# Attention probabilities turned by a transposing DMA instead of TensorE products, in a four-layer graph network on one core

## The chip, the core and the metric

The kernel runs on one core of a Trainium2 chip. The metric is device time in microseconds (us); lower is better. The core has a matrix engine (TensorE, PE in the rows; its weight loads are PEld), VectorE (DVE), ScalarE (ACT), GpSimd (POOL), SyncE (SP), whose instructions here only issue transfers and wait, and 16 DMA engines that carry the transfers. TensorE writes its results to PSUM; the other data lie in SBUF.

## The reference, cut to what matters

Sixteen graphs of 512 nodes with 256 features pass through four layers, each on relu(layernorm(x)) and added to x. The third layer, where the change lies, is attention with 8 heads of 32 features, whose scores are multiplied by the graph's weights:

```python
def _L2_gnn_ref(x, adj_matrix, bond_matrix, Wq, bq, Wk, bk, Wv, bv, Wo, bo, seq_len):
    ...
    q, k, v = (proj(Wq, bq), proj(Wk, bk), proj(Wv, bv))
    scores = jnp.einsum('bhqd,bhkd->bhqk', q, k) * SCALE
    mask = (adj_matrix + bond_matrix)[:, None, :, :]
    scores = scores * mask
    attn = jax.nn.softmax(scores, axis=-1)
    ctx = jnp.einsum('bhqk,bhkd->bhqd', attn, v)
...
h = jnp.maximum(_layernorm(x, axis=-1), 0.0)
x = x + _L2_gnn_ref(h, adj, adj, ...)
```

The others are a mean aggregation (layer 0), two hypergraph convolutions with a layer norm between them (layer 1) and a normalised graph convolution with tanh (layer 3).

## The kernel before

All 16 graphs (batches) are worked one after another as a software pipeline. Per batch there is a front (layers 0 and 1, PSUM banks `front`), a back (projections and attention scores, PSUM banks `back`) and a late part (PSUM banks `turned`, the output projection and layer 3). Most products are made in two or three passes of a high and a low part (`_hi`, `_lo`), so that they keep float32 accuracy.

Attention is 32 units per batch, a head by 128 query rows each. A unit goes through these steps:

- `scores` on TensorE: products of queries and keys into a `back` bank, for two units at once;
- `scores` on VectorE: multiplies by the graph's weights `adj_b`, takes the row maximum, writes `masked[:, t % 3]` in SBUF (L973). Three slots are in use in turn;
- `scores` on ScalarE: negates the maximum (L1119) and takes the exponential in place (L1121);
- `probs_turn` on TensorE: four 128x128 transposes by a product with the identity, into a `turned` bank (L683);
- `probs` on ScalarE: copies the bank, scaled, to `probsT_hi` in float16 (L1128);
- `probs` on VectorE: the remainder of the bank minus that copy, to `probsT_lo` in float16 (L979);
- `context` on TensorE: eight products with the values into a `mixed` bank (L700);
- after every fourth unit `weigh` on VectorE sums the parts and divides by the row sums (L988, L990, L997).

Semaphores guard each buffer: a unit of VectorE's `scores` may overwrite its `masked` slot when the transposes of the unit three before are done, and the two `turned` banks and the two `probsT` slots alternate in the same way.

What sets the order on each engine is a table written out by hand, `WHEN`: for each engine and stage the rank at which each of its steps stands. `in_order` adds `b * period` to the rank, with the number of steps per batch as the period, and sorts; an engine then works its list strictly in order, and whatever stands behind a waiting step waits too. So the front of the next batch is interleaved with the attention of the present one. SyncE has its own list of loads (`load_x`, `load_adjT`, `load_edge_w`, `load_adj`, `load_adj_b`) and the store of the result. `load_adj_b` brings the 1 MB of weights that VectorE's `scores` multiply by. The first step of attention also needs the split of the values, `value_parts`, which goes from VectorE (L961) to GpSimd (L1243) and back (L955). GpSimd also makes the small layer norm terms (L1189 to L1197) and adds residuals on whole tiles (`base1`, L1210 to L1221; `base2`, L1234).

## Time and profile before

| what | value |
|---|---|
| time, median of 2 runs | 2121.97 us (2121.18 to 2122.75) |
| the profiled execution's own time | 2122.55 us |
| its span, first to last instruction | 2120.8 us |
| busy: PE, PEld | 1800.3 us (85%), 1502.4 us (71%) |
| busy: DVE, ACT, POOL | 1623.9 us (77%), 1296.8 us (61%), 484.0 us (23%) |
| mean granted TensorE clock | 0.94 of full speed |
| DMA | 77.55 MB, mean 37 GB/s |

Busy time is the union of an engine's instruction spans. Matmuls are pipelined, so a group's busy time is far less than its count times the mean duration of one; what a group costs is its busy time. An idle time in the rows is put down to what ended it.

### The profile page before, as it was taken

To read this page: it belongs to the slowest core of one execution; us is meant where nothing else is said; L and a number is where in the kernel's file an instruction comes from. 1 tells how busy PE (TensorE), PEld (TensorE's weight loads), DVE (VectorE), ACT (ScalarE), POOL (GpSimd) and SP (SyncE) were. 2 spreads that over 40 slices of the span, in tenths; PEclk is the share of its full clock that TensorE was granted. 3 is DMA by queue.
4 is the path that set the end of the run, shared out by engine and by line. 5 is a ranking of instruction groups with operands and counts; after the bars stand their busy time and mean duration, and the time that the engine had idled before them with its cause. 6 is when DMAs were issued, how large, how long until landed. Compare 5 with 4: busy or idle time off the path is not lost. (4 is left out here: it accounts for less than half of the span.)

```text
span 2120.8 us, 40024 instructions
## 1 busy us (share of the span) xinstructions
PE 1800.3 (85%) x14352; PEld 1502.4 (71%) x14352; DVE 1623.9 (77%) x4347; ACT 1296.8 (61%) x3089; POOL 484.0 (23%) x539
## 2 busy tenths in 40 slices
PE   2679898898989989898998989899898989988875
PEld 2567777777777777777776777777777777776754
DVE  4358788887878887787888878778887878878574
ACT  1238566674757657476665847666584766747463
POOL 0222140222204032230403223040221304022110
PEclk8889999999999999999999999999999999999988
DMA  4010110101011010101101010110101011010000
GB/s 134 30 46 31 46 41 30 37 20 55 31 46 41 13 45 29 56 31 46 41 2 55 32 55 31 45 41 2 55 31 56 31 46 46 2 40 2 31 1 10
DMA packets 49507, 77.55 MB, mean 37 GB/s; under 512 B 3104, under 2 KB 22304, under 8 KB 49312
## 3 DMA queue, kind: packets, MB, share of 16 engines
q1 hardware_dynamic: 49312, 74.99, 10.6%
q8 instruction: 117, 1.92, 0.4%
q14 instruction: 78, 0.64, 0.1%
HBM read 66.59 MB, written 8.39 MB: 35 GB/s over the span
## 5 line engine op out<-in xcount | busy, mean ns | idle before, releaser
L1128 ACT ACTIVATE probsT_hi<-turned 128x512 f16<-128x512 f32 x512 | 300.9, 591 | 195.4 <-PE turned L683 149.5
L979 DVE SCALAR_TENSOR_TENSOR probsT_lo<-turned,probsT_hi 128x512 f16<-128x512 f32 x512 | 347.0, 686 | 92.6 <-ACT probsT_hi L1128 91.7
L973 DVE CUSTOM_DVE_ANT_0 masked<-back,adj_b 128x512 f32<-128x512 f32 x512 | 341.1, 687 | 71.1 <-PE back L674 41.9
L1121 ACT ACTIVATE masked<-masked,minus_top 128x512 f32<-128x512 f32 x512 | 370.1, 723 | 16.6
L683 PE MATMUL turned<-ident,masked 128*128 128x128 f32 x2048 | 328.9, 286 | 27.7 <-ACT masked L1121 15.8
L683 PEld LDWEIGHTS turned<-ident,masked 128*128 128x128 f32 x2048 | 229.4, 145 | 82.5 <-issue 47.7
L700 PE MATMUL mixed<-v_parts,probsT_hi 128*128 128x96 bf16 x2048 | 236.6, 211 | 28.5 <-DVE probsT_lo L979 20.2
L700 PEld LDWEIGHTS mixed<-v_parts,probsT_hi 128*128 128x128 f16 x2048 | 181.8, 100 | 93.3 <-issue 41.9
L700 PE MATMUL mixed<-v_parts,probsT_lo 128*128 128x96 bf16 x2048 | 234.4, 210 | 0.0
L1189 POOL TENSOR_TENSOR norm_var<-norm_mv,eps 128x4 f32<-128x4 f32 x64 | 13.0, 204 | 819.7 <-DVE norm_mv L785 814.7
L700 PEld LDWEIGHTS mixed<-v_parts,probsT_lo 128*128 128x128 f16 x2048 | 186.1, 100 | 2.8
L674 PE MATMUL back<-g_hi,bT_hi 32*128 32x512 f32 x512 | 129.1, 496 | 45.9 <-DVE top L973 44.4
L525 PE MATMUL front<-w_hi,fT_hi 128*128 128x512 f32 (+1 forms) x384 | 145.9, 380 | 4.5 <-DVE fT_lo L792 3.0
L536 PE MATMUL front<-fT_hi,H 128*128 128x256 f32 x512 | 132.7, 297 | 12.6 <-POOL fT_lo L1202 9.7
L1062 ACT ACTIVATE fT_hi<-front 128x512 fp32r<-128x512 f32 x96 | 56.6, 591 | 136.8 <-PE front L518 97.9
L526 PE MATMUL front<-w_lo,fT_hi 128*128 128x512 f32 (+1 forms) x384 | 137.5, 358 | 0.0
L527 PE MATMUL front<-w_hi,fT_lo 128*128 128x512 f32 (+1 forms) x384 | 137.3, 358 | 0.0
L1119 ACT ACTIVATE minus_top<-top 128x1 f32<-128x1 f32 x512 | 99.4, 194 | 57.3 <-DVE top L973 54.1
L536 PE MATMUL front<-fT_lo,H 128*128 128x256 f32 x512 | 127.1, 286 | 0.0
L674 PEld LDWEIGHTS back<-g_hi,bT_hi 32*128 32x128 f32 x512 | 49.8, 183 | 101.8 <-issue 77.5
L575 PE MATMUL front<-proj,adjT_f 128*128 128x257 f32 x512 | 121.2, 384 | 0.8 <-ACT proj L1073 0.8
L518 PE MATMUL turned<-ident,work 128*128 128x128 f32 x128 | 31.5, 428 | 97.7 <-ACT work L1056 97.7
(183 smaller groups left out, 4831.1 us busy)
## 6 DMA issues: line engine op xcount, KB each, us to landing
adjT_f<-in_adjT SPq DMA_DIRECT2D x16, 1024.0 KB, 5.4
adj_f<-in_adj SPq DMA_DIRECT2D x64, 256.0 KB, 4.3
adj_b<-in_adj SPq DMA_DIRECT2D x16, 1024.0 KB, 6.9
x<-in_x SPq DMA_DIRECT2D x16, 512.0 KB, 4.1
out_x<-x SPq DMA_DIRECT2D x16, 512.0 KB, 2.9
edge_w<-in_adj SPq DMA_DIRECT2D x16, 256.0 KB, 5.7
x<-in_w0T SPq DMA_DIRECT2D x2, 256.0 KB, 2.8
work<-in_w1T SPq DMA_DIRECT2D x1, 512.0 KB, 5.8
```

The source lines that it names most:

```text
L525: nc.tensor.matmul(dst, lh, rh, start=(i == 0), stop=False)
L526: nc.tensor.matmul(dst, lh, rl, start=False, stop=False)
L527: last = nc.tensor.matmul(dst, ll, rh, start=False, stop=(i == n - 1))
L536: last = nc.tensor.matmul(dst, l, rr, start=(i == 0 and k == 0), stop=(i == n - 1 and k == 1))
L575: last = nc.tensor.matmul(front.tile(u)[:, 0:D + 1], adjT_f[:, k, cols(t)], proj[:, k, D:2 * D + 1], start=(k == 0), stop=(k == NTILE - 1))
L674: last = nc.tensor.matmul(back.tile(B_SCORES + t)[:], q[0][rows, mt, cols(qt)], k[1][rows, mt, :], start=(i == 0), stop=(i == 2))
L683: last = nc.tensor.transpose(turned.tile(t)[:, cols(k)], masked[:, t % SLOTS, cols(k)], ident[:])
L700: last = nc.tensor.matmul(dst, part[:, t % 2, cols(k)], v, start=(k == 0 and part is probsT_hi), stop=(k == NTILE - 1 and part is probsT_lo))
L973: back.drain(nv.tensor_tensor_reduce(out=masked[:, t % SLOTS], in0=back.tile(u)[:], in1=adj_b[:, unit_of(t)[2]], scale=1.0, scalar=-3e38, ...
L979: turned.drain(nv.scalar_tensor_tensor(probsT_lo[:, t % 2], turned.tile(t)[:], PROB_SCALE, probsT_hi[:, t % 2], ALU.mult, ALU.subtract), t)
L1121: act(masked[:, t % SLOTS], masked[:, t % SLOTS], ACT.Exp, bias=minus_top[:, t:t + 1], accum_out=prob_sum[:, t:t + 1]).then_inc(exp_done.s ...
L1128: act(probsT_hi[:, t % 2], turned.tile(t)[:], ACT.Copy, scale=PROB_SCALE).then_inc(probsT_upper.semaphore, 1)
```

## The change

The probabilities are no longer transposed on TensorE from float32. ScalarE copies the exponentials, still in row form, scaled, to the upper half of `prob_rows` in float16 (`probs`), VectorE writes the remainder to the lower half (`probs`), and then SyncE issues one transposing DMA per unit (`turn_probs`): 128 partitions by 1024 float16, as eight blocks of 128x128, from `prob_rows` to `probsT`, both in SBUF. TensorE's `context` reads `probsT`. `prob_rows` and `probsT` have three slots each, counted through all batches. A `masked` slot is now free when VectorE's `probs` of the unit three before is done. ScalarE's `probs` waits for the DMA of the unit three before, and the DMA waits for VectorE's `probs` of its own unit and for the `context` of the unit three before. The `turned` banks keep only the late part. Two constants of the start move to other buffers. All the numbers of `WHEN` are new.

```diff
--- before.py
+++ after.py
@@ -86,113 +86,113 @@
...
-        "probs": [4, 6, 8, 11, 14, 17, 20, 21, 24, 27, 29, 32, 36, 38, 40, 43, 46, 52, 54, 57, 62, 63, 68, 70, 75,
-            77, 82, 84, 88, 93, 95, 98],
...
+        "turn_probs": [0, 2, 3, 4, 5, 7, 8, 9, 10, 11, 12, 13, 14, 15, 16, 17, 18, 19, 20, 21, 22, 23, 24, 25, 27,
+            28, 29, 30, 31, 33, 34, 35],
+        "store": [39],
...
@@ -212,8 +212,8 @@
 F_USES = 28
 B_TURN2, B_QUERIES, B_KEYS, B_VALUES, B_SCORES = 0, 2, 4, 6, 8
 B_USES = B_SCORES + NT
-T_PROBS, T_TURN_CTX, T_OUTPUT2, T_TURN3, T_PROJECT3, T_AGG3 = 0, NT, NT + 2, NT + 4, NT + 6, NT + 8
-T_USES = NT + 10
+T_TURN_CTX, T_OUTPUT2, T_TURN3, T_PROJECT3, T_AGG3 = 0, 2, 4, 6, 8
+T_USES = 10
 
 
 def gnn_stack(nc, x, adj, adjT, w0T, w1T, b1, gamma_cols, beta_cols, w2T, b2, wqT, bq_cols,
@@ -272,9 +272,7 @@
 
 
         x1s = sb("x1", [P, 2, NTILE, D])
-        adj_f = sb("adj_f", [P, 2, N])
         adjT_f = sb("adjT_f", [P, NTILE, N])
-        edge_w = sb("edge_w", [P, N])
         h01 = sb("h01", [P, NTILE, D])
         proj = sb("proj", [P, NTILE, 2 * D + 2])
         r = proj[:, :, 0:DH]
@@ -292,6 +290,7 @@
         fT_hi, fT_lo = sb("fT_hi", [P, DT, N], F32R), sb("fT_lo", [P, DT, N], F32R)
         m_hi, m_lo = sb("m_hi", [P, NTILE, D], F32R), sb("m_lo", [P, NTILE, D], F32R)
         split_hi, split_lo = view(fT_hi, NTILE, D), view(fT_lo, NTILE, D)
+        adj_f, edge_w = sb("adj_f", [P, 2, N]), sb("edge_w", [P, N])
         rT_hi = [fT_hi[:, 0], fT_hi[:, 1], view(m_hi, DT, N)[:, 0], view(m_hi, DT, N)[:, 1]]
         rT_lo = [fT_lo[:, 0], fT_lo[:, 1], view(m_lo, DT, N)[:, 0], view(m_lo, DT, N)[:, 1]]
 
@@ -309,12 +308,13 @@
         qk_lo = [bT_lo, view(g_lo, DT, N)]
         x3 = sb("x3", [P, NTILE, D])
         v_parts = sb("v_parts", [P, NTILE, HEADS, PARTS, HD], BF16)
-        SLOTS = 3
+        SLOTS, ROW_SLOTS, TURNED_SLOTS = 3, 3, 3
         masked = sb("masked", [P, SLOTS, N])
+        prob_rows = sb("prob_rows", [P, ROW_SLOTS, 2, N], F16)
+        probsT = sb("probsT", [P, TURNED_SLOTS, 2, N], F16)
         top, minus_top = sb("top", [P, NT]), sb("minus_top", [P, NT])
         prob_sum = sb("prob_sum", [P, NT])
         prob_inv = sb("prob_inv", [P, NT])
-        probsT_hi, probsT_lo = sb("probsT_hi", [P, 2, N], F16), sb("probsT_lo", [P, 2, N], F16)
 
 
         def part_of(tensor, at, a, b):
@@ -324,8 +324,8 @@
         raw = dict(w0=part_of(x3, 0, DT, 2 * D), w1=part_of(work, 0, DT, DH), w2=part_of(ctx_n, 0, HT, D),
                    wq=part_of(adj_b, 0, DT, D), wk=part_of(adj_b, 2 * D, DT, D), wv=part_of(adj_b, 4 * D, DT, D),
                    wo=part_of(adj_b, 6 * D, DT, D), w3=part_of(x2, 0, DT, D))
-        mean_w = part_of(masked, HT * D, 1, P)[:, 0]
-        w2g = part_of(masked, 0, HT, D)
+        mean_w = proj[:, 0, 0:P]
+        w2g = part_of(h01, 0, HT, D)
 
 
         loaded = sem("loaded")
@@ -382,7 +382,8 @@
         AT_copied, AT_done, gcn_scale_done = signal("AT_copied"), signal("AT_done", NTILE), signal("gcn_scale_done")
         v_part1, v_rest1, v_part2, v_part3 = (signal(n) for n in ("v_part1", "v_rest1", "v_part2", "v_part3"))
         neg_done, exp_done = signal("neg_done", NT), signal("exp_done", NT)
-        probsT_upper = signal("probsT_upper", NT)
+        probs_upper, probs_lower = signal("probs_upper", NT), signal("probs_lower", NT)
+        probs_turned = [sem(f"probs_turned{i}") for i in range(TURNED_SLOTS)]
         context_done = signal("context_done", NT)
         prob_inv_done, ctx_done = signal("prob_inv_done", HEADS), signal("ctx_done", HEADS)
         base2_done = signal("base2_done")
@@ -439,6 +440,10 @@
         def pair(g):
             return slice(2 * g, 2 * g + 2)
 
+        def wait_turned(eng, unit):
+
+            eng.wait_ge(probs_turned[unit % TURNED_SLOTS], (unit // TURNED_SLOTS + 1) * DMA)
+
         def halves(tile):
             return tile[:].rearrange("p (t c) -> p t c", c=D)
 
@@ -499,13 +504,23 @@
                         back.wait_drained(sp, b - 1, B_SCORES + t)
                 sp.dma_start(adj_b[:], adj_v[b]).then_inc(adj_b_loaded.semaphore, DMA)
 
+            def turn_probs(b, t):
+
+                unit = b * NT + t
+                wait(sp, probs_lower, b, t + 1)
+                if unit >= TURNED_SLOTS:
+                    sp.wait_ge(context_done.semaphore, unit - TURNED_SLOTS + 1)
+                sp.dma_start(probsT[:, unit % TURNED_SLOTS].rearrange("p c (k q) -> p (c k) q", q=P),
+                             prob_rows[:, unit % ROW_SLOTS].rearrange("p c n -> p (c n)"),
+                             transpose=True).then_inc(probs_turned[unit % TURNED_SLOTS], DMA)
+
             def store(b, _):
                 wait(sp, result_done, b, 2)
                 sp.dma_start(out_v[b], x3[:]).then_inc(stored.semaphore, DMA)
 
             program(sp, "sync", {"load_x": load_x, "load_adjT": load_adjT,
                                  "load_edge_w": load_edge_w, "load_adj": load_adj,
-                                 "load_adj_b": load_adj_b,  "store": store})
+                                 "load_adj_b": load_adj_b,  "turn_probs": turn_probs, "store": store})
             wait(sp, stored, B - 1, DMA)
 
 
@@ -676,13 +691,6 @@
                         if i == 2:
                             back.fill(last, B_SCORES + t)
 
-            def probs_turn(b, t):
-                wait(pe, exp_done, b, t + 1)
-                turned.wait_free(pe, b, t)
-                for k in range(NTILE):
-                    last = nc.tensor.transpose(turned.tile(t)[:, cols(k)], masked[:, t % SLOTS, cols(k)], ident[:])
-                turned.fill(last, t)
-
             def context(b, t):
                 if t == 0:
                     wait(pe, v_part1, b, 1)
@@ -690,16 +698,17 @@
                     wait(pe, v_part3, b, 1)
                 if t % 4 == 0:
                     mixed.wait_free(pe, b, t // 4)
-                turned.wait_drained(pe, b, t)
+                unit = b * NT + t
+                wait_turned(pe, unit)
                 q, row = t % 4 // 2, t % 2
                 dst = mixed.tile(t // 4)[:, 2 * q * PARTS * HD:2 * (q + 1) * PARTS * HD].rearrange(
                     "p (c h d) -> p h c d", c=PARTS, h=2)[:, row]
                 for k in range(NTILE):
                     v = v_parts[:, k, head_of(t)]
-                    for part in (probsT_hi, probsT_lo):
-                        last = nc.tensor.matmul(dst, part[:, t % 2, cols(k)], v,
-                                                start=(k == 0 and part is probsT_hi),
-                                                stop=(k == NTILE - 1 and part is probsT_lo))
+                    for part in range(2):
+                        last = nc.tensor.matmul(dst, probsT[:, unit % TURNED_SLOTS, part, cols(k)], v,
+                                                start=(k == 0 and part == 0),
+                                                stop=(k == NTILE - 1 and part == 1))
                 last.then_inc(context_done.semaphore, 1)
 
             def turn_ctx(b, t):
@@ -736,7 +745,7 @@
                 "queries": lambda b, t: project_qk(b, B_QUERIES + t, "wq", t),
                 "keys": lambda b, t: project_qk(b, B_KEYS + t, "wk", t),
                 "values": values,
-                "scores": scores, "probs": probs_turn, "context": context,
+                "scores": scores, "context": context,
                 "turn_ctx": turn_ctx, "output2": output2,
                 "turn3": turn3, "project3": project3, "aggregate3": aggregate3,
             })
@@ -966,18 +975,21 @@
                 u = B_SCORES + t
                 if t == 0:
                     wait(ve, adj_b_loaded, b, DMA)
-                if t >= SLOTS:
-                    turned.wait_filled(ve, b, t - SLOTS)
+                unit = b * NT + t
+                if unit >= SLOTS:
+                    ve.wait_ge(probs_lower.semaphore, unit - SLOTS + 1)
                 back.wait_filled(ve, b, u)
                 ve.sem_inc(passed, 1)
-                back.drain(nv.tensor_tensor_reduce(out=masked[:, t % SLOTS], in0=back.tile(u)[:],
+                back.drain(nv.tensor_tensor_reduce(out=masked[:, unit % SLOTS], in0=back.tile(u)[:],
                                                    in1=adj_b[:, unit_of(t)[2]], scale=1.0, scalar=-3e38, op0=ALU.mult,
                                                    op1=ALU.max, accum_out=top[:, t:t + 1]), u)
 
             def probs(b, t):
-                wait(ve, probsT_upper, b, t + 1)
-                turned.drain(nv.scalar_tensor_tensor(probsT_lo[:, t % 2], turned.tile(t)[:], PROB_SCALE,
-                                                     probsT_hi[:, t % 2], ALU.mult, ALU.subtract), t)
+                unit = b * NT + t
+                rows = prob_rows[:, unit % ROW_SLOTS]
+                wait(ve, probs_upper, b, t + 1)
+                nv.scalar_tensor_tensor(rows[:, 1], masked[:, unit % SLOTS], PROB_SCALE, rows[:, 0],
+                                        ALU.mult, ALU.subtract).then_inc(probs_lower.semaphore, 1)
 
             def weigh(b, h):
 
@@ -1118,15 +1130,17 @@
                 back.wait_drained(ac, b, B_SCORES + t)
                 act(minus_top[:, t:t + 1], top[:, t:t + 1], ACT.Copy, scale=-1.0).then_inc(neg_done.semaphore, 1)
                 wait(ac, neg_done, b, t + 1)
-                act(masked[:, t % SLOTS], masked[:, t % SLOTS], ACT.Exp, bias=minus_top[:, t:t + 1],
+                unit = b * NT + t
+                act(masked[:, unit % SLOTS], masked[:, unit % SLOTS], ACT.Exp, bias=minus_top[:, t:t + 1],
                     accum_out=prob_sum[:, t:t + 1]).then_inc(exp_done.semaphore, 1)
 
             def probs(b, t):
-                if not (isinstance(b, int) and b == 0 and t < 2):
-                    wait(ac, context_done, b, max(t - 1, 0))
-                turned.wait_filled(ac, b, t)
-                act(probsT_hi[:, t % 2], turned.tile(t)[:], ACT.Copy, scale=PROB_SCALE).then_inc(
-                    probsT_upper.semaphore, 1)
+                unit = b * NT + t
+                wait(ac, exp_done, b, t + 1)
+                if unit >= ROW_SLOTS:
+                    wait_turned(ac, unit - ROW_SLOTS)
+                act(prob_rows[:, unit % ROW_SLOTS, 0], masked[:, unit % SLOTS], ACT.Copy, scale=PROB_SCALE).then_inc(
+                    probs_upper.semaphore, 1)
 
             def project3(b, g):
                 wait(ac, gcn_scale_done, b, 1)
```

The new order at three places. On SyncE, one batch's worth of its list, before:

```order
L500 DMA adj_b<-in_adj 128x4x512
L492 DMA adj_f<-in_adj 128x512
L504 DMA out_x<-x 128x4x256
L481 DMA adjT_f<-in_adjT 128x4x512
L485 DMA edge_w<-in_adj 128x512
L492 DMA adj_f<-in_adj 128x512
L474 DMA x<-in_x 128x4x256
L492 DMA adj_f<-in_adj 128x512 x2
```

and now, from the store of one batch to the store of the next:

```order
L519 DMA out_x<-x 128x4x256
L505 DMA adj_b<-in_adj 128x4x512
L513 DMA_TRANSPOSE probsT<-prob_rows 128x8x128
L490 DMA edge_w<-in_adj 128x512
L513 DMA_TRANSPOSE probsT<-prob_rows 128x8x128 x4
L497 DMA adj_f<-in_adj 128x512
L513 DMA_TRANSPOSE probsT<-prob_rows 128x8x128 x19
L486 DMA adjT_f<-in_adjT 128x4x512
L513 DMA_TRANSPOSE probsT<-prob_rows 128x8x128 x5
L497 DMA adj_f<-in_adj 128x512
L513 DMA_TRANSPOSE probsT<-prob_rows 128x8x128 x3
L479 DMA x<-in_x 128x4x256
```

The load of `adj_b` for a batch stood ahead of the store of the batch before it and now stands behind it; the 1 MB load of `adjT_f` for a later batch stands between the 24th and the 25th transposing DMA.

On VectorE, where the attention of a batch begins (`v_parts` is the split of the values, `HTr` a mask of the next batch's front), before:

```order
L934 TENSOR_TENSOR AT<-AT,ident 128x128 x4
L950 TENSOR_TENSOR ctx_n<-back,bv_rows 128x512 x2
L961 CAST v_parts<-ctx_n 128x32x32
L850 TENSOR_SCALAR HTr,edge_size<-adjT_f 128x512
L955 CAST v_parts<-ctx_n 128x32x32
L850 TENSOR_SCALAR HTr,edge_size<-adjT_f 128x512 x2
L973 ISA masked,top<-back,adj_b 128x512
```

and now:

```order
L943 TENSOR_TENSOR AT<-AT,ident 128x128 x4
L959 TENSOR_TENSOR ctx_n<-back,bv_rows 128x512 x2
L970 CAST v_parts<-ctx_n 128x32x32
L964 CAST v_parts<-ctx_n 128x32x32
L983 ISA masked,top<-back,adj_b 128x512
```

Three of the four masks `HTr` moved from ahead of the first masked scores to behind them.

On VectorE, where the attention of a batch ends (`ctx_n<-mixed` is `weigh`), before:

```order
L973 ISA masked,top<-back,adj_b 128x512
L973 ISA top 128x1
L979 SCALAR_TENSOR_TENSOR probsT_lo<-turned,probsT_hi 128x512
L988 TENSOR_REDUCE ctx_n<-mixed 128x2x64
L990 RECIPROCAL prob_inv<-prob_sum 128x4
L997 TENSOR_TENSOR ctx_n<-ctx_n,prob_inv 128x2x64
L979 SCALAR_TENSOR_TENSOR probsT_lo<-turned,probsT_hi 128x512 x2
L793 SCALAR_TENSOR_TENSOR m_lo<-front,edge_inv,m_hi 128x256 x2
L988 TENSOR_REDUCE ctx_n<-mixed 128x2x64
```

and now:

```order
L991 SCALAR_TENSOR_TENSOR prob_rows<-masked,prob_rows 128x512
L1000 TENSOR_REDUCE ctx_n<-mixed 128x2x64
L1002 RECIPROCAL prob_inv<-prob_sum 128x4
L1009 TENSOR_TENSOR ctx_n<-ctx_n,prob_inv 128x2x64
L991 SCALAR_TENSOR_TENSOR prob_rows<-masked,prob_rows 128x512
L1000 TENSOR_REDUCE ctx_n<-mixed 128x2x64
L1002 RECIPROCAL prob_inv<-prob_sum 128x4
L1009 TENSOR_TENSOR ctx_n<-ctx_n,prob_inv 128x2x64
L802 SCALAR_TENSOR_TENSOR fT_lo<-front,norm_r_rstd,fT_hi 128x256 x4
L1000 TENSOR_REDUCE ctx_n<-mixed 128x2x64
```

Between the last remainder of the batch and its last `weigh` there now stand another `weigh` and four pieces of front work, where two pieces stood before.

## Rows read from the trace of the kernel before

**Rows 1.** The profile's page: span, and busy time of each engine.

```profile
span 2120.8 us, 40024 instructions
...
PE 1800.3 (85%) x14352; PEld 1502.4 (71%) x14352; DVE 1623.9 (77%) x4347; ACT 1296.8 (61%) x3089; POOL 484.0 (23%) x539
```

**Rows 2.** Busy time by stretch: one batch's attention, the rest of its interval; the last attention.

```profile
core 0: us, PE busy (x) PEld busy (x) DVE busy (x) ACT busy (x) POOL busy (x), PEclk, DMA share, GB/s
1021.40:1105.30 83.90, 76.88 (x681) 62.02 (x680) 69.43 (x183) 63.37 (x163) 21.04 (x20) 0.98 0.06 20
1105.30:1145.50 40.20, 32.91 (x218) 29.70 (x218) 30.82 (x89) 17.45 (x31) 9.20 (x14) 0.92 0.23 73
...
2016.00:2084.00 68.00, 50.07 (x474) 37.11 (x474) 50.35 (x118) 47.00 (x128) 5.30 (x3) 0.87 0.01 1
```

**Rows 3.** Scores on TensorE, first and last start: whole span, then the last batch.

```profile
L674 PE MATMUL back<-g_hi,bT_hi x512: 460/492/791, 150.2 to 2076.5; 32*128 32x512 f32 x171
...
L674 PE MATMUL back<-g_hi,bT_hi x32: 460/494/791, 2014.0 to 2076.5; 32*128 32x512 f32 x32
```

**Rows 4.** The costliest groups of instructions of the page, those of attention.

```profile
L1128 ACT ACTIVATE probsT_hi<-turned 128x512 f16<-128x512 f32 x512 | 300.9, 591 | 195.4 <-PE turned L683 149.5
L979 DVE SCALAR_TENSOR_TENSOR probsT_lo<-turned,probsT_hi 128x512 f16<-128x512 f32 x512 | 347.0, 686 | 92.6 <-ACT probsT_hi L1128 91.7
L973 DVE CUSTOM_DVE_ANT_0 masked<-back,adj_b 128x512 f32<-128x512 f32 x512 | 341.1, 687 | 71.1 <-PE back L674 41.9
L683 PE MATMUL turned<-ident,masked 128*128 128x128 f32 x2048 | 328.9, 286 | 27.7 <-ACT masked L1121 15.8
```

**Rows 5.** Groups by shape, whole span; the last row from one interval (1021.4 to 1145.5).

```profile
L988 DVE TENSOR_REDUCE ctx_n<-mixed 128x128 f32<-128x384 f32 x128 | 70.6, 551 | 4.8 <-PE mixed L700 4.8
...
L837 DVE SCALAR_TENSOR_TENSOR adj_f<-adj_f,edge_w 128x512 f32<-128x512 f32 x64 | 44.0, 687 | 0.0
...
L1085 ACT ACTIVATE proj<-proj 128x512 f32<-128x512 f32 x64 | 38.2, 621 | 4.8 <-DVE proj L891 4.8
...
L793 DVE SCALAR_TENSOR_TENSOR fT_lo<-front,norm_r_rstd,fT_hi 128x256 fp32r<-128x256 f32 x64 | 26.5, 477 | 8.2 <-ACT fT_hi L1062 8.2
...
L850 DVE TENSOR_SCALAR_CACHE_REDUCE HTr<-adjT_f 128x512 fp32r<-128x512 f32 x4 | 2.6, 678 | 0.0
```

**Rows 6.** Instructions in order of time: GpSimd's and VectorE's that overlap.

```profile
1050.49 2.41 POOL L1210 TENSOR_TENSOR x<-x,h 128x1024 f32<-128x1024 f32 x1
...
1052.24 0.81 DVE L997 TENSOR_TENSOR ctx_n<-ctx_n,prob_inv 128x128 f32<-128x128 f32 x1
1064.11 0.29 DVE L997 TENSOR_TENSOR ctx_n<-ctx_n,prob_inv 128x128 f32<-128x128 f32 x1
...
2016.91 2.81 DVE L955 CAST v_parts<-ctx_n 128x1024 bf16<-128x1024 f32 x1 [2.23 <-POOL ctx_n L1243]
...
2016.83 2.34 POOL L1234 TENSOR_TENSOR x<-x,bo_rows 128x1024 f32<-128x1024 f32 x1
```

**Rows 7.** DMA issues by line (last number: us from issue to landing), and SyncE's queue.

```profile
q1 hardware_dynamic: 49312, 74.99, 10.6%
...
adjT_f<-in_adjT SPq DMA_DIRECT2D x16, 1024.0 KB, 5.4
...
out_x<-x SPq DMA_DIRECT2D x16, 512.0 KB, 2.9
...
adj_f<-in_adj SPq DMA_DIRECT2D x2, 256.0 KB, 2.5
```

**Rows 8.** In time: after the keys' products, the values', the store, the first masked scores.

```profile
1012.86 0.39 PE L525 MATMUL front<-w_hi,fT_hi 128*128 128x512 f32 x1
...
1014.26 0.28 PE L525 MATMUL back<-wv_hi,cT_hi 128*128 128x256 f32 x1
...
1013.70 0.39 SPq L504 DMA_DIRECT2D out_x<-x  x1
...
1022.88 0.69 DVE L973 CUSTOM_DVE_ANT_0 masked<-back,adj_b 128x512 f32<-128x512 f32 x1
```

193 lines of the change are left out of this document (96 added, 97 removed).

## The prediction

> **What bounds the kernel now.** I first read the page's busy line: TensorE is busy 85%, VectorE 77%, ScalarE 61% [rows 1]. That is a mean over stages, so I cut the trace by batch. Scores start at 150.2 us for the first batch and at 2014.0 us for the last [rows 3]; (2014.0 - 150.2) / 15 = 124.25 us per batch is paid 15 times, the rest of the 2120.8 us once. One such interval has two parts [rows 2]. In the 83.9 us of attention TensorE is busy 76.88 us, 91.6%, VectorE 69.4 and ScalarE 63.4. In the 40.2 us that follow (late part, projections of the next batch, some front work) nobody is full: TensorE has 32.9 and VectorE 30.8. The granted clock is 0.98 of 2.4 GHz in attention. So attention is bound by TensorE, the rest by a chain of small steps. Waits agree: ScalarE's copy sat 149.5 us behind the transposes, VectorE's remainder 91.7 us behind that copy [rows 4].
>
> **TensorE's transposes.** 2048 of them cost 328.9 us of busy time [rows 4], 20.6 us per batch. All lie in attention: 76.9 - 20.6 = 56.3 us remain there. TensorE then stops being the bound, so its saving is not the gain. Next is VectorE with 69.4 us, ScalarE close behind with 63.4.
>
> **VectorE's and ScalarE's work per unit** hardly changes. The remainder from PSUM takes 686 ns; an operation of the same kind and size on two SBUF inputs took 687 ns [rows 4, 5]. ScalarE's copy took 591 ns from PSUM, and an activation of that size within SBUF 621 ns: 32 x 0.03 = 1 us per batch, hidden, since ScalarE has 20 us to spare in attention. The order moves three masks `HTr` of 0.68 us from ahead of attention into it [rows 5]: VectorE's attention work becomes 69.4 + 2.0 = 71.4 us.
>
> **A collision that is new.** The old remainder had one input in PSUM; the new one has both in SBUF. Where VectorE works on two SBUF inputs while GpSimd works, the trace shows a stop: L997 takes 0.29 us alone and 0.81 us when started 0.66 us before the end of a GpSimd addition of 2.41 us; a cast (L955) took 2.81 us where GpSimd's L1234 had started 0.08 us ahead of it [rows 6]. It waits for the end and then does its work. GpSimd is busy 21.0 of attention's 83.9 us [rows 2], mostly in additions of 2.3 or 2.4 us, so a quarter of the 32 remainders, 8, may meet one, each with a stop of 0 to 2.4 us. I take 0.5 us x 8 = 4 us, about the 0.52 us of the L997 above; bounds 0 (they fall between) and 8 x 1.0 = 8.
>
> The Trainium skill, page "SBUF — State Buffer", section "Who interferes with whom", says that a VectorE instruction with two SBUF inputs and a GpSimd instruction that reads SBUF exclude each other for their whole length, whoever comes first. By that rule, the rows above are what to expect, and it speaks against this change; so its sum would be nearer to the upper bound of 8 us than to nothing.
>
> **The transposing DMA.** No row shows one. Its 256 KB as a plain load landed after 2.5 us; 1 MB after 5.4 [rows 7]. Queue 1 moved 74.99 MB in 10.6% of the span, 225 us, so 0.334 MB per us: 256 KB are 0.8 us of transfer, and the fixed part is 2.5 - 0.8 = 1.7 us. Lower bound: like the plain one, 2.5 us to landing, 0.8 us of the queue. Upper bound: each of the 8 x 128 rows of 256 bytes is a packet, at the mean 16 x 225 / 49312 = 73 ns of a packet, on 16 engines: 64 x 73 ns = 4.7 us of the queue and 6.4 us to landing. Below zero isn't possible: nothing turns data for nothing. I take 3 us to landing, near the plain row, as it has the same bytes.
> Page "VectorE: DVE Perf Modes" of the Trainium skill, section "The three transpose paths", has 1309 ns for one 128x128 block turned by DMA; if blocks added up, a unit would be an estimated 10.5 us. "Advanced Engine Details and Errata", section "X-Bar Transpose (TRN2)", calls such DMAs as fast as regular ones, which would be the lower bound. No row here decides between them.
>
> What the DMA holds up: the copy of unit t+3 waits for it. The loop is copy 0.6, remainder 0.7, some 1.0 of waiting in the two orders, then the DMA, over three units: (2.3 + 3) / 3 = 1.8 us. VectorE needs (71.4 + 4) / 0.93 / 32 = 2.53 us per unit, so the loop is covered, up to 3 x 2.53 - 2.3 = 5.3 us of DMA. At the end of attention it is bare: after the last remainder come DMA 3.0 and the last products 0.5; VectorE has a `weigh` (0.55 for the sum, 0.29 for L997, some 0.2 for the small one between) and four pieces of front work meanwhile, 1.0 + 4 x 0.48 = 2.9 us [rows 5, 6]. Cost 0.6 us. The load of `adjT_f` ahead of the 25th DMA puts 1 MB / 0.334 = 3.1 us in its way, 6.1 us in all against the 5.3 covered: 0.4 us, up to 3. Of SyncE's other waits among the attention's DMAs, those of `load_edge_w` and of the first `load_adj` are for masks made before attention, that of `load_adjT` for a mask that VectorE makes near the 18th unit; those of the store and of the last loads stand behind the 32nd DMA.
>
> **The load of adj_b** is now issued behind the store. TensorE has issued the key products by 1012.86, the store goes out at 1013.70, and VectorE's first masked scores start at 1022.88 [rows 8], 10.0 us after the keys. The new order drops two passes between keys and values (1014.26 - 1012.86 = 1.4 us) and two masks (2 x 0.6 us as they follow each other) ahead of the scores: 7.4 us. But `adj_b` lands at 0.8 + 0.4 of issue + 1.6 (0.5 MB of the store ahead) + 5.4 = 8.2 us after the keys. So this stretch gives 1.8 us, not 2.6, and the 40.2 us become 38.4; bounds 37.6 and 40.2.
>
> **Sum.** How full can a bound engine be here? TensorE managed 91.6%; I take 93% for VectorE, as three slots keep work waiting for it; bounds 91.6% and 97%. Attention (71.4 + 4) / 0.93 = 81.1, bare DMA and `adjT_f` 1.0, the rest 38.4: 120.5 us against 124.25, so -3.75 x 15 = -56 us. Start and last batch stay: the last attention takes 68.0 us with VectorE busy only 50.4 [rows 2], paced by waits, and what the lost bank waits give there, the DMA takes. The profiled execution's own time is 2122.55 us, 1.75 above its span and 0.6 above the median: 2122.55 - 56 - 0.6 = 2066 us. The kindest terms give 71.4 / 0.97 + 38.4 = 112.0 per batch, 1938 us; the unkindest short of a slow DMA, 79.4 / 0.916 + 6 + 40.2 = 132.9, 2252 us.
>
> **Rivals.**
> 1. VectorE packs well and hardly meets GpSimd: (71.4 + 1) / 0.96 + 0.5 + 38.4 = 114.3, -149 us: 1973. For it: its idle time before was largely the wait for transposes. Against: rows 6.
> 2. The gain is given back on VectorE: 8 us of stops, 79.4 / 0.93 + 1.5 + 38.4 = 125.3, +16 us: 2138, no change that can be told. For it: rows 6, and ScalarE would be 85% full too, in step with VectorE. Against: it needs every addition of GpSimd's to meet a remainder at its worst.
> 3. Slower: the transposing DMA paces attention through the three `prob_rows` slots. It decides from 5.3 us to landing. At 6.4: (2.3 + 6.4) / 3 = 2.9 us per unit, 92.6 + 5 + 38.4 = 136.0, +11.8 x 15, and +25 in the last batch: 2324. If its queue time is 4.7 us per unit, one after another, attention is 150 us and the kernel some 3200. For it: the packet row; against: the same bytes went in 2.5 us.
> That TensorE doesn't lose the work is no rival: the built order has no such product left.
>
> **How the numbers follow.** Forecast 0.41, rival 1 0.11, rival 2 0.25, rival 3 0.23. About 2% is what a measurement of this kernel can tell from no change: 2080 to 2164 us. The forecast's own spread (1990 to 2110) puts a twentieth of all into that band; rival 1 and the rest of the forecast are faster: 0.48. Rival 2 and that twentieth: 0.28. Rival 3 and a little of 2: 0.24. The range runs from 1955 to 2250, with about 0.05 below and 0.13 above. The forecast's own range is 1990 to 2110.
>
> **What the new profile would show.** TensorE's busy time about 1470 us; no transposes but those of layers. VectorE's remainder still about 690 ns by its shortest, with a tail up to 3 us that lies over GpSimd's additions, and mean idle time ahead of it small. VectorE's busy share in attention above 90%. DMA issues of 256 KB landing after about 3 us. Wrong if ScalarE's copy waits mainly for the DMA (rival 3), if remainders never stretch (rival 1), or if attention takes 84 us with VectorE 95% busy (rival 2). Scores of neighbouring batches should start about 120 us apart.

## The result, and the profile after

The changed kernel takes **2243.11 us** (median of 2 runs, 2239.15 to 2247.06) against 2121.97: ratio 1.057, 95% interval 1.049 to 1.065. It is 121 us slower; the forecast was 56 us faster.

The page of the changed kernel, span and busy line, answers to [rows 1]; its queue row and the transposing DMA's row (last number: median us from issue to landing) answer to [rows 7]:

```profile
span 2245.2 us, 36451 instructions
...
PE 1750.8 (78%) x12304; PEld 1414.5 (63%) x12304; DVE 1658.2 (74%) x4347; ACT 1314.7 (59%) x3089; POOL 521.6 (23%) x539
...
q1 hardware_dynamic: 589984, 209.27, 45.7%
...
adjT_f<-in_adjT SPq DMA_DIRECT2D x16, 1024.0 KB, 5.8
adj_b<-in_adj SPq DMA_DIRECT2D x16, 1024.0 KB, 6.3
probsT<-prob_rows SPq DMA_TRANSPOSE x512, 3.2
```

No engine's share of the span is larger than before. TensorE's 2048 transposes are gone, yet its busy time fell by 49.5 us, not by 329. The mean granted clock of the whole run was 0.848 of 2.4 GHz, 0.940 before.

The stretches that answer to [rows 2], cut again at the first scores, at the last piece of attention and at the next first scores; behind them the scores' first and last start, of the whole span and of the last batch, as in [rows 3]:

```profile
core 0: us, PE busy (x) PEld busy (x) DVE busy (x) ACT busy (x) POOL busy (x), PEclk, DMA share, GB/s
1074.90:1171.30 96.40, 77.72 (x560) 59.88 (x560) 72.23 (x184) 65.27 (x164) 26.20 (x22) 0.82 0.60 114
1171.30:1207.70 36.40, 30.42 (x208) 27.63 (x208) 29.95 (x88) 16.86 (x30) 6.66 (x11) 0.95 0.19 58
...
L689 PE MATMUL back<-g_hi,bT_hi x512: 461/495/792, 149.2 to 2195.3; 32*128 32x512 f32 x171
...
L689 PE MATMUL back<-g_hi,bT_hi x32: 462/788/792, 2129.8 to 2195.3; 32*128 32x512 f32 x32
```

(2129.8 - 149.2) / 15 = 132.0 us per batch against 124.25: +117 us of the 124 by which the span grew; the last batch adds the rest. The stretch behind attention became 3.8 us shorter. **Attention became 12.5 us longer, and in it VectorE, which was to be 93% full, is busy 72.23 of 96.40 us, 75%.** Of the 12.5 us, 4.4 lie between the first and the last masked scores (81.2 us against 76.8) and 6.1 behind them, up to the last sum of a weighing (11.7 against 5.6). Between the first and the last masked scores VectorE is busy 65.50 us of 81.2, 81%, against 83% before (the rows stand below, beside those of e17). By either cut it is far from 93%. So the question is what VectorE waits for. The page's groups, answering to [rows 4], and the weighing's row of [rows 5]:

```profile
L983 DVE CUSTOM_DVE_ANT_0 masked<-back,adj_b 128x512 f32<-128x512 f32 x512 | 344.7, 685 | 108.2 <-PE back L689 69.7
L991 DVE SCALAR_TENSOR_TENSOR prob_rows<-masked,prob_rows 128x512 f16<-128x512 f32 x512 | 375.8, 744 | 65.9 <-ACT prob_rows L1142 65.2
L1142 ACT ACTIVATE prob_rows<-masked 128x512 f16<-128x512 f32 x512 | 313.4, 622 | 77.5 <-DMA probsT<-prob_rows 71.9
L709 PE MATMUL mixed<-v_parts,probsT 128*128 128x96 bf16 x4096 | 289.7, 228 | 47.2 <-DMA probsT<-prob_rows 45.3
L689 PE MATMUL back<-g_hi,bT_hi 32*128 32x512 f32 x512 | 151.3, 578 | 214.1 <-DVE top L983 198.9
...
L1000 DVE TENSOR_REDUCE ctx_n<-mixed 128x128 f32<-128x384 f32 x128 | 70.7, 552 | 61.9 <-PE mixed L709 61.9
```

Read against before: VectorE's idle time ahead of masked scores 71.1 -> 108.2, ahead of the weighing's sum 4.8 -> 61.9, ahead of remainders 92.6 -> 65.9. The largest new wait is TensorE's: 199 us behind VectorE's masked scores before it may fill the two score banks again, against 44 before. TensorE waits for VectorE and VectorE for TensorE, in turn. VectorE's masked scores, by what ended the idle time ahead of them (us, times):

```profile
L983 DVE CUSTOM_DVE_ANT_0 masked<-back,adj_b x512: 656/685/694, 152.8 to 2198.3; 128x512 f32<-128x512 f32 x171
...
  PE back L689: 69.7, 74
  DVE prob_rows L991: 23.7, 110
...
  PE back L689: 198.9, 122
```

The same last line of the kernel before:

```profile
  PE back L674: 44.4, 73
```

In the changed kernel's view the second line is a wait that names VectorE itself: 110 times the masked score finds its slot freed only by the remainder just ahead in VectorE's own list, and waits 0.215 us, by the mean of these, until that has ended. Part of a pair in TensorE's order of time, with the granted clock of 5-us stretches there:

```profile
1101.80 0.50 PE L689 MATMUL back<-g_hi,bT_hi 32*128 32x512 f32 x2 [2.30 <-DVE top L983]
...
1105.79 0.79 PE L689 MATMUL back<-g_hi,bT_hi 32*128 32x512 f32 x2 [1.55 <-DVE top L983]
...
1109.62 0.82 PE L709 MATMUL mixed<-v_parts,probsT 128*128 128x96 bf16 x8 [1.44 <-DMA probsT<-prob_rows]
1111.50 0.79 PE L689 MATMUL back<-g_hi,bT_hi 32*128 32x512 f32 x2 [1.06 <-DVE top L983]
...
1114.95 0.41 PE L551 MATMUL front<-fT_hi,H 128*128 128x256 f32 x1
1115.17 0.41 PE L551 MATMUL front<-fT_lo,H 128*128 128x256 f32 x1
...
1117.53 0.28 PE L551 MATMUL front<-fT_hi,H 128*128 128x256 f32 x1
1117.64 0.28 PE L551 MATMUL front<-fT_lo,H 128*128 128x256 f32 x1
```

```profile
1100.00:1105.00 5.00, 2.21 (x22) 1.53 (x22) 4.46 (x17) 3.80 (x10) 1.96 (x4) 0.84 0.69 128
1105.00:1110.00 5.00, 2.78 (x20) 1.88 (x20) 3.56 (x11) 4.93 (x15) 1.33 (x2) 0.50 0.98 139
1110.00:1115.00 5.00, 3.94 (x21) 3.04 (x19) 3.51 (x7) 3.76 (x12) 4.92 (x3) 0.50 0.57 105
1115.00:1120.00 5.00, 5.00 (x39) 4.52 (x38) 3.73 (x12) 2.87 (x8) 4.23 (x3) 0.79 0.29 54
```

In the 5 us in which TensorE's clock fell to the lower of its two levels, 1.2 GHz, TensorE was busy 2.21 us; a layer product then follows the one before it at 0.22 us, later, at the full clock, at 0.11. Before, attention ran at a mean of 0.98, here at 0.82.

Last, the end of attention, TensorE and then VectorE: contexts 30 and 31, and the sums of the last two weighings.

```profile
1034.61 0.52 PE L709 MATMUL mixed<-v_parts,probsT 128*128 128x96 bf16 x8 [1.01 <-DMA probsT<-prob_rows]
1035.66 0.35 PE L551 MATMUL front<-fT_hi,H 128*128 128x256 f32 x1 [0.54 <-DVE fT_lo L802]
...
1037.62 0.51 PE L709 MATMUL mixed<-v_parts,probsT 128*128 128x96 bf16 x8
```

```profile
1029.39 0.69 DVE L991 SCALAR_TENSOR_TENSOR prob_rows<-masked,prob_rows 128x512 f16<-128x512 f32 x1
1031.46 0.56 DVE L1000 TENSOR_REDUCE ctx_n<-mixed 128x128 f32<-128x384 f32 x1 [1.37 <-PE mixed L709]
...
1038.18 0.56 DVE L1000 TENSOR_REDUCE ctx_n<-mixed 128x128 f32<-128x384 f32 x1 [2.66 <-PE mixed L709]
```

1.37 + 2.66 = 4.0 us per batch. The last remainder ends at 1030.1, but its DMA is issued only at 1033.3, as the source view of SyncE's DMAs shows:

```profile
L513 SPq DMA_TRANSPOSE probsT<-prob_rows x2: 1231/1232/1232, 1031.5 to 1033.3; - x2
...
DMA to landing us min/median/max: 3.1/3.1/3.1
```

By the code the DMA of unit 31 waits for the context of unit 28, which must give back one of the three `probsT` slots, and that one ended just before. So it landed at 1033.3 + 3.1 = 1036.4, and its context, which also stands behind sixteen edge products in TensorE's list, started at 1037.6. Two things hold it: the slot, and the place in the list.

That leaves four suspects: the DMA with its slots, the collisions with GpSimd, the lower clock, and the order with its banks and slots. Every time below stands beside 2119.4 to 2123.0 us for the kernel before on the same chips, and the ratio is to that.

### The profile page after: what moved, and what is told of

It reads as the page before. It is cut to its first block and busy times, and to the rows that moved or that the text cites. A ratio compares the mean times of both kernels' runs of the same rounds, so it can differ in the third digit from the quotient of the medians.

```text
span 2245.2 us, 36451 instructions
## 1 busy us (share of the span) xinstructions
PE 1750.8 (78%) x12304; PEld 1414.5 (63%) x12304; DVE 1658.2 (74%) x4347; ACT 1314.7 (59%) x3089; POOL 521.6 (23%) x539
## 2 busy tenths in 40 slices
DMA packets 590168, 211.59 MB, mean 94 GB/s; under 512 B 543776, under 2 KB 562976, under 8 KB 589984
## 3 DMA queue, kind: packets, MB, share of 16 engines
q1 hardware_dynamic: 589984, 209.27, 45.7%
## 5 line engine op out<-in xcount | busy, mean ns | idle before, releaser
L983 DVE CUSTOM_DVE_ANT_0 masked<-back,adj_b 128x512 f32<-128x512 f32 x512 | 344.7, 685 | 108.2 <-PE back L689 69.7
L991 DVE SCALAR_TENSOR_TENSOR prob_rows<-masked,prob_rows 128x512 f16<-128x512 f32 x512 | 375.8, 744 | 65.9 <-ACT prob_rows L1142 65.2
L1142 ACT ACTIVATE prob_rows<-masked 128x512 f16<-128x512 f32 x512 | 313.4, 622 | 77.5 <-DMA probsT<-prob_rows 71.9
L709 PEld LDWEIGHTS mixed<-v_parts,probsT 128*128 128x128 f16 x4096 | 231.2, 110 | 152.3 <-issue 85.3
L709 PE MATMUL mixed<-v_parts,probsT 128*128 128x96 bf16 x4096 | 289.7, 228 | 47.2 <-DMA probsT<-prob_rows 45.3
L551 PE MATMUL front<-fT_hi,H 128*128 128x256 f32 x512 | 155.5, 332 | 17.9 <-POOL fT_lo L1216 9.7
L551 PE MATMUL front<-fT_lo,H 128*128 128x256 f32 x512 | 147.6, 317 | 0.0
L551 PEld LDWEIGHTS front<-fT_hi,H 128*128 128x128 f32 x512 | 117.4, 229 | 29.5 <-issue 26.5
L689 PE MATMUL back<-g_lo,bT_hi 32*128 32x512 f32 x512 | 123.9, 462 | 0.0
L689 PE MATMUL back<-g_hi,bT_lo 32*128 32x512 f32 x512 | 123.9, 461 | 0.0
L551 PEld LDWEIGHTS front<-fT_lo,H 128*128 128x128 f32 x512 | 117.5, 229 | 0.0
L1000 DVE TENSOR_REDUCE ctx_n<-mixed 128x128 f32<-128x384 f32 x128 | 70.7, 552 | 61.9 <-PE mixed L709 61.9
L540 PEld LDWEIGHTS front<-w_hi,fT_hi 128*128 128x128 f32 x384 | 84.8, 221 | 44.1 <-issue 32.9
```

The lines of the kernel that those rows point to most:

```text
L540: nc.tensor.matmul(dst, lh, rh, start=(i == 0), stop=False)
L551: last = nc.tensor.matmul(dst, l, rr, start=(i == 0 and k == 0), stop=(i == n - 1 and k == 1))
L689: last = nc.tensor.matmul(back.tile(B_SCORES + t)[:], q[0][rows, mt, cols(qt)], k[1][rows, mt, :], start=(i == 0), stop=(i == 2))
L709: last = nc.tensor.matmul(dst, probsT[:, unit % TURNED_SLOTS, part, cols(k)], v, start=(k == 0 and part == 0), stop=(k == NTILE - 1 and pa ...
L983: back.drain(nv.tensor_tensor_reduce(out=masked[:, unit % SLOTS], in0=back.tile(u)[:], in1=adj_b[:, unit_of(t)[2]], scale=1.0, scalar=-3e3 ...
L991: nv.scalar_tensor_tensor(rows[:, 1], masked[:, unit % SLOTS], PROB_SCALE, rows[:, 0], ALU.mult, ALU.subtract).then_inc(probs_lower.semaph ...
```

## Experiments: the DMA, its slots and the collisions

**e2, e7: no DMA.** The context reads `prob_rows` as it lies, so the output isn't the attention's. In e2 three slots are left in all, in e7 six. Cut:

```diff
-                wait_turned(pe, unit)
+                wait(pe, probs_lower, b, t + 1)
...
-nc.tensor.matmul(dst, probsT[:, unit % TURNED_SLOTS, part, cols(k)], v,
+nc.tensor.matmul(dst, prob_rows[:, unit % ROW_SLOTS, part, cols(k)], v,
...
-                    wait_turned(ac, unit - ROW_SLOTS)
+                    ac.wait_ge(context_done.semaphore, unit - ROW_SLOTS + 1)
```

> The changed kernel without the transposing DMA: context reads prob_rows as they are (not transposed, so this step's result is another one) as soon as VectorE has written the remainder, and a slot is free when the context three units before is done. Theory 2: the time falls well below 2122 us, to 2060 or less. Theory 1: it falls by little, under 60 us, since TensorE has as little to do as before and the clock stays near 0.85. Theory 3: falls by under 60 us too.

2630.1 us. With three slots the copy of unit t stands behind the context of unit t-3, 623.5 us in all: the turned slots do not only hold the DMA's output, they let TensorE's contexts lag. As a test of the DMA's cost it fails, and e7 mends it.

> No transposing DMA, at an equal depth: prob_rows gets six slots, context reads them untransposed (its result is another one) when VectorE has written them, and the copy of unit t+6 waits for the context of unit t. This is the changed kernel with a DMA that takes no time. Theory A: near 2100 us or below. Theories B and C: above 2200 us.

2258.0 us, ratio 1.064 (1.062 to 1.065). **Without any DMA and with six slots it is as slow.** TensorE's wait for VectorE is even larger (238.4 us). But something else moved too: the mean remainder is 820 ns here for 744, which is 512 x 0.076 = 39 us more of VectorE's time. The fair neighbour is e6 below, with deep slots, the DMA and the same 820 ns: against that one the DMA's duration costs nothing.

**e5, e6: four and five slots** for rows and turned halves (`ROW_SLOTS, TURNED_SLOTS = 4, 4` and `5, 5`).

> The changed kernel with four instead of three slots of prob_rows and of probsT, nothing else. Theory A (a loop of four units: the DMA of unit t+3 waits for the context of unit t, which stands in TensorE's list behind the scores of units up to t+7 and blocks of front work, and the copy of unit t+6 waits for that DMA of 3.2 us): one slot more widens the loop, time falls clearly, by 60 us or more from 2243. Theory B (VectorE's stops behind GpSimd) and theory C (the new list itself, whatever the slots): no change within 1%.

> Five slots of each. Theory A: a little below the run with four, since ScalarE then hardly waits for a DMA; 2100 to 2180 us. Theories B and C: 2243 us within 1%.

2239.4 and 2245.8 us, ratios 1.055 (1.053 to 1.057) and 1.058 (1.056 to 1.059): 4 us less and 3 more. The copy's wait for the DMA went from 71.9 to 1.5 us and under. The sum is nothing, but it is a sum of two changes: here too the mean remainder rose from 744 to 820 ns, 39 us of VectorE's time. What the slots are worth by themselves is seen further down, between e1 and e11.

**e8: GpSimd's four large operations of `base1` made 128x4.** The sums that they form are left out. The last of the four:

```diff
-                ng.tensor_tensor(x1, x1, h01[:], ALU.add).then_inc(base1_done.semaphore, 1)
+                ng.tensor_tensor(shift_weight[:], row_count[:], node_inv[:], ALU.mult).then_inc(base1_done.semaphore, 1)
```

> The changed kernel with GpSimd's four additions on whole tiles per batch (the residual of layer 1) replaced by four on 128x4, so layer 1 lacks its residual and shift. Theory B: VectorE's remainder no longer takes up to 1.97 us, mean back from 744 to some 690 ns; its stops cost 28 us of VectorE in all, and up to twice that through waits: 2190 to 2215 us. Theories A and C: less than 20 us faster.

2241.3 us, ratio 1.056 (1.054 to 1.058). Remainders have a mean of 728 ns there, 744 in the changed kernel, so only 8 of the 30 us of stops went, and no time that can be told. This doesn't try what the other 22 us cost.

## Experiments: the clock, and the old order

**e1, e4: four or eight transposes of the constant `ident` per unit**, into a bank that is idle in attention. They compute nothing; TensorE has again as many transposes as before, or twice as many.

```diff
+            def warm(b, t, n):
...
+                for k in range(n):
+                    nc.tensor.transpose(turned.tile(k // 4)[:, cols(k % 4)], ident[:], ident[:])
...
+                warm(b, t, 4)
                 wait_turned(pe, unit)
```

> The changed kernel with four transposes of the constant identity per unit added to TensorE ahead of each context, into the idle late banks: as much TensorE work as the change took away, needed by nobody. Theory 1 (the clock: TensorE with less to do is granted a lower clock, and its front blocks then hold everybody up): granted clock back from 0.85 to about 0.94, time falls below 2180 us, perhaps to the 2066 forecast. Theory 2 (the DMA's 3.2 us behind three slots sets the pace): time stays at 2243 us or rises by up to 30. Theory 3 (the new order, and VectorE's stops behind GpSimd): stays at 2243 or rises.

> Eight idle transposes per unit instead of four, the DMA in place. Theory 1: the clock rises further, towards 0.97, and the time is at or below that with four, unless TensorE becomes full: eight cost 32 x 1.0 us per batch, 56 + 33 = 89 us of work in attention, so it may be 20 to 60 us slower than with four. Theories 2 and 3: slower than the changed kernel, by the added work where TensorE is in the path.

2245.9 us (ratio 1.062, 1.057 to 1.066) and 2363.6 (1.115). The clock rose from 0.848 to 0.927 and 0.94: most of its fall thus came from TensorE's missing work. The time did not move with it. The idle products take time themselves, so this bounds the clock's net worth, not its own.

**e3: both, no DMA with three slots and idle transposes.**

> Both edits at once: no transposing DMA (the products read the untransposed rows) and the four idle transposes per unit. If both theories 1 and 2 hold, this is the fastest, near 2000 us, and the two gains add up. If only the clock matters, it equals the run with idle transposes alone. If only the DMA, it equals the run without the DMA, or is slower by up to 30 us. If neither (theory 3), it stays above 2180 us.

2693.0 us: spoiled by the slots as e2 is.

**e9, e12: the new data path in the order of before** (the old lists of TensorE, VectorE, ScalarE and GpSimd; four slots each), without and with four idle transposes.

> The changed kernel's data path (row-form halves, one transposing DMA per unit) in the order that before gives to TensorE, VectorE, ScalarE and GpSimd (SyncE keeps the new list; four masked, row and turned slots, because VectorE's old list has four scores ahead of a remainder). Theory A (the new order costs the 121 us, by putting pairs of units through the two back banks in phase with VectorE): near the kernel before or under it, 2060 to 2130 us. Theory B (the lower granted clock, which fell from 0.94 to 0.85 with TensorE's transposes gone, costs it): the clock stays near 0.85 and the time within 2% of the changed kernel, 2200 to 2290. Theory C (the old order is made for a path with no 3 us to landing in it, so contexts stand too close behind their units): slower than the changed kernel, over 2290, and TensorE's idle time before the context products names the DMA.

> The kernel of the old order above with four transposes of a constant into an otherwise idle bank ahead of each context, so TensorE has again the number of transposes that it had before. Theory A (order): no faster than without them, since they only add TensorE time; under 2130 us both. Theory B (clock): the granted clock is back at 0.92 or more and the time returns to 2100 to 2150, clearly under the same kernel without them. Theory C (contexts too close behind the DMA): the wait for the DMA stays, over 2250, at whatever clock.

2681.8 and 2644.2 us, ratios 1.264 and 1.248. Theory A fell in this form: the old order is far worse. The context products' row of e9 (its idle time last) says why, since they stand close behind their remainders there:

```profile
L699 PE MATMUL mixed<-v_parts,probsT 128*128 128x96 bf16 x4096 | 342.7, 248 | 513.0 <-DMA probsT<-prob_rows 512.7
```

One microsecond per unit for a DMA of 3 us. A new order had to come with this data path. What the one it got costs by itself, undoing it whole couldn't show. In e12 the idle products, which lifted the clock from 0.776 to 0.854, did come with 38 us less, in a kernel that stands in waits for its DMAs.

**e11: four idle transposes with five row and turned slots.**

> The changed kernel in its own order with four idle transposes per unit and five row and turned slots. The idle transposes alone gave 2246 us at clock 0.927, the five slots alone 2246 at 0.849. If the DMA was what took the place of the clock once that was up (ScalarE's copies stood 105 us behind it there), both together give 2130 to 2200. If the order sets the time, 2230 to 2260 again.

2208.8 us, ratio 1.042 (1.040 to 1.045), between the two ranges expected. It is 37 us under e6, at clock 0.932. I can't give this to the clock: the remainders' mean is 741 ns here and 820 in e6, 512 x 0.079 = 40 us of VectorE's time. It is also 37 us under e1 (ratios 1.042 and 1.062, with intervals well apart), and that pair differs in nothing but the slots, three against five of `prob_rows` and `probsT`: the clock is 0.927 and 0.932, the mean remainder 744 and 741 ns, and the copy's wait for the DMA went from 105.5 us to none. **So the three slots that the DMA works through do cost, some 37 us where nothing else moves,** and e5 and e6 hid it under 39 us more of stops. (Both e1 and e11 have the idle products; without them this wasn't tried.)

## Experiments: order, masked slots, score banks

**e13: two places exchanged in TensorE's list.** Context 31 goes ahead of the sixteen edge products, context 27 ahead of a block of twelve.

```diff
-        "contract1": [-41, -39, -38, -36],
-        "edges2": [-32, -28],
+        "contract1": [-41, -39, -37, -36],
+        "edges2": [-31, -28],
-            53, 56, 59, 61, 62, 63, 65],
+            53, 56, 58, 61, 62, 63, 64],
```

> The changed kernel with two places of TensorE's list exchanged at the end of attention and nothing else: the context of unit 31 ahead of the sixteen edge products that stand before it, and that of unit 27 ahead of a block of twelve of the next batch's products. Theory D (the new list itself holds the time: VectorE waits 61.9 us for the weighing, mostly behind these two blocks, where before waited 4.8): the wait before the weighing falls to 20 to 35 us and the time by 15 to 40 us, to 2205 to 2230. Theory B (the clock): it stays at 0.85 and the time at 2235 to 2250, since what is moved ahead is only given back by the edge products that come later.

2251.1 us, ratio 1.062 (1.058 to 1.067): no gain, where 15 to 40 us were expected. The weighing's wait did fall, 61.9 to 27.4 us, but two other waits of VectorE's took its place: ahead of `fT_lo` (L802) 28.1 became 43.8, ahead of `cT_lo` (L802) 22.7 became 38.2. And the DMA of unit 31 still had to wait for its slot.

**e14: a fourth masked slot, with four and five of the others** (`SLOTS, ROW_SLOTS, TURNED_SLOTS = 4, 4, 5`; e5 and e6 had seemed to show that the other two numbers alone give nothing).

> The changed kernel with four slots for masked scores, four for rows and five turned. In the changed kernel 23.7 us of VectorE's idle time before masked scores is its own remainder, which releases the slot just ahead. If that bubble is on the path, 2215 to 2230 us; if it only fills time in which VectorE would wait for TensorE or ScalarE, 2238 to 2250 as with the rows' slots alone, and the idle time turns up behind those two.

**2191.1 us**, ratio 1.034 (1.031 to 1.036): 52 us less, more than the 13 to 28 expected, though no list changed. The source view of the masked scores, as above:

```profile
L983 DVE CUSTOM_DVE_ANT_0 masked<-back,adj_b x512: 657/684/693, 152.1 to 2138.5; 128x512 f32<-128x512 f32 x171
...
  issue: 64.2, 72
  PE back L689: 13.7, 24
  DVE prob_rows L991: 0.2, 1
...
  PE back L689: 166.5, 122
```

The 0.215 us behind its own remainder is gone. But the 52 us are not the fourth masked slot's alone. The copy's wait for the DMA fell from 71.9 to 1.0 us as well, as in e5, and this time the stops did not rise by much with it (mean remainder 758 ns, 820 in e5). With 37 us for the other slots (e1 to e11) and 512 x 0.014 = 7 us more of stops, the masked slot is left with an estimated 52 + 7 - 37 = 22 us, about the 23.7 us of its wait. No run changed it by itself. What "issue" hides, this view doesn't show.

**e15: exchange and slots together.**

> Both edits together, exchange and slots 4, 4, 5. Theory D: 2180 to 2220 us, the two gains added. Theory B: no more than 10 us under the changed kernel, at a clock of 0.85, since TensorE with its slower products is what VectorE waits for.

2175.0 us, ratio 1.026 (1.024 to 1.028): with the deeper slots the exchange is worth 16 us, where with three it was worth nothing. That fits the end of attention above, where context 31 had two holds and e13 took away only one; the wait ahead of the weighing is 11.5 us here.

**e16: the same with four idle transposes.**

> Both edits and four transposes of a constant per unit. With the slots of the rows alone the idle transposes gave 2209 us at clock 0.932. If the order and the clock each hold a share, they add: 2150 to 2190 us at 0.93, against 2180 to 2220 without the transposes. If the order alone holds the time, the transposes cost here instead: over the same kernel without them.

2175.2 us, ratio 1.026, at clock 0.935 against 0.865: nothing.

**e18, e17: four score banks.** The transposes' two PSUM banks are free in attention now, so odd pairs of units go there. e18 is the changed kernel with this alone, e17 is e15 with it.

```diff
+        def bank_of(t):
+            return turned if t // 2 % 2 else back
+        def use_of(t):
+            return (0 if t // 2 % 2 else B_SCORES) + t // 4 * 2 + t % 2
...
-                    back.wait_free(pe, b, B_SCORES + t)
+                    bank_of(t).wait_free(pe, b, use_of(t))
```

> The changed kernel with the four score banks and nothing else. If the two banks alone cost the 121 us (theory: TensorE, in order, loses its place whenever VectorE is late with a pair, and its context and side products are late with it), 2120 to 2180. If the three masked slots bind first, as the 52 us of the fourth slot say, little: 2210 to 2240.

> The kernel with the exchange and slots 4, 4, 5, and its score products put alternately into the two back banks and the two banks that the probabilities no longer use, so TensorE can be two pairs ahead of VectorE. If the alternation of TensorE and VectorE over two banks is what is left (TensorE idle 169 us behind VectorE's masked scores there), that idle time falls under 60 us and the time to 2090 to 2140, at or under the kernel before. If VectorE's own chain (masked, exponent, copy, remainder, in the order of its list) sets the stretch, 2150 to 2175 and VectorE's idle time moves from the masked scores to the remainders.

**e18: 2172.2 us**, ratio 1.024 (1.021 to 1.026), 71 us less by the banks alone. **e17: 2139.9 us**, ratio 1.008 (1.006 to 1.011): 103 of the 121 us are back. Of e17, the page's groups and two stretches, from a batch's first masked scores to its last and on to the next batch's first:

```profile
L997 DVE SCALAR_TENSOR_TENSOR prob_rows<-masked,prob_rows 128x512 f16<-128x512 f32 x512 | 399.1, 790 | 68.9 <-ACT prob_rows L1148 68.6
L715 PE MATMUL mixed<-v_parts,probsT 128*128 128x96 bf16 x4096 | 286.4, 226 | 115.7 <-DMA probsT<-prob_rows 113.3 <-DVE ctx_n L1006 1.5
L695 PE MATMUL back<-g_hi,bT_hi 32*128 32x512 f32 x256 | 70.2, 543 | 19.9 <-DVE ctx_n L965 14.5 <-DVE top L989 5.4
```

```profile
1031.20:1105.90 74.70, 59.27 (x462) 43.45 (x461) 67.63 (x169) 58.68 (x149) 23.05 (x20) 0.91 0.68 122
1105.90:1154.10 48.20, 41.26 (x310) 37.09 (x310) 36.89 (x105) 22.94 (x45) 9.49 (x14) 0.96 0.31 81
```

The same two stretches of the changed kernel and then of before:

```profile
1078.40:1159.60 81.20, 64.39 (x444) 48.01 (x443) 65.50 (x169) 59.34 (x150) 23.41 (x20) 0.80 0.61 112
1159.60:1211.20 51.60, 43.72 (x327) 39.49 (x327) 36.68 (x103) 22.79 (x44) 9.41 (x14) 0.95 0.28 75
```

```profile
1022.90:1099.70 76.80, 69.93 (x614) 55.77 (x612) 63.70 (x170) 59.19 (x153) 19.62 (x18) 0.98 0.07 22
1099.70:1146.90 47.20, 39.76 (x286) 35.86 (x286) 36.45 (x102) 21.62 (x40) 10.52 (x15) 0.93 0.20 62
```

TensorE's 199 us behind masked scores are 5 (the `DVE top` of its row), and the masked stretch is 74.7 us, 6.5 under the changed kernel and 2.1 under before, with VectorE 67.63 / 74.7 = 91% full. That is nearly what the forecast had wanted of attention, and yet it gives almost nothing against before: VectorE has 67.63 us of work there for 63.70, and of the 3.9 us more the remainders' stops are some 3.3. Behind it stand 48.2 against 47.2 us. This batch is a short one of e17. By the mean of the 14 middle batches the masked stretch is 75.9 us in e17, 76.1 before and 80.3 in the changed kernel, and VectorE is 89, 83 and 82% full in it. TensorE's wait for the DMA is now 113 us, which costs only where something else waits for it.

**e19: e17 with two idle transposes per unit**, into the 128 columns of the context's own bank that nothing reads.

> The four-bank kernel with exchange and slots, and two transposes of a constant ahead of each context, into the 128 columns of the context's own bank that nothing reads. TensorE stands 113 us behind the DMA before contexts there, so it has room for them. If the clock holds a share once TensorE no longer waits for VectorE: the granted clock goes from 0.87 to 0.90 or more and the time to 2110 to 2130, at or under the kernel before. If TensorE's speed is hidden behind VectorE and the waits for the DMA: 2130 to 2150, no change.

2132.4 us, ratio 1.004 (1.002 to 1.006), clock 0.902 against 0.869; TensorE's wait for the DMA fell from 113 to 59.7 us. That is 7.5 us less than e17, with intervals that just overlap, and within 2% of before, but not under it. No kernel tried beats the one before.

## Why the prediction was wrong

**The bound: half right, then wrong.** TensorE did cease to be full in attention. The step that failed is "How full can a bound engine be here? ... I take 93% for VectorE, as three slots keep work waiting for it". Measured: 72.23 / 96.40 = 75% in the forecast's own cut, and 81% between the first and the last masked scores, hardly other than the 83% before. The three masked slots kept no work waiting: 110 times the slot needed was the one that VectorE's own remainder had just left. With two score banks TensorE could be one pair ahead and no more, and stood 199 us behind VectorE; with four banks and nothing else changed (e18) 71 us came back, and with the slots and the exchange (e17) VectorE was 89 to 91% full between its masked scores. Attention with its DMA terms was to take 82.1 us and took 96.4; 14.3 us, 15 times, are 215, more than the 177 by which the time was off. I had asked how full VectorE could be and not by what it is fed. [rows 4] had the sign: even before, VectorE stood 41.9 us behind TensorE's scores, when a slot was given back by TensorE's transposes ahead of the remainder. None of the three rivals had this mechanism. That 2243 us lies inside the stated 1955 to 2250 is luck: the upper end was meant for other mechanisms, and the direction was wrong.

**TensorE's busy time**, forecast 1471 us, was 1750.8. A context product took 228 ns by the mean for 210 and 211, a layer product L551 332 for 297 (L536 before). Part of this is the lower clock, which the forecast left out: at 0.927, in e1, the context product took 214 ns. The split between clock and scattered issue stays open.

**Work per unit, right.** Remainders have 672 ns at the shortest and 685 by the median, a copy 622 (forecast 690 and 621); VectorE's work in attention is 72.2 us for 71.4 + 4.

**Collisions, real and over-sized.** In the changed kernel's source view the remainders run from their normal time to 1965 ns. Below it is one of them in time, with the GpSimd addition that was under way when it started:

```profile
L991 DVE SCALAR_TENSOR_TENSOR prob_rows<-masked,prob_rows x512: 672/685/1965, 156.3 to 2201.2; 128x512 f16<-128x512 f32 x171
...
1111.54 2.81 POOL L1224 TENSOR_TENSOR x<-x,h 128x1024 f32<-128x1024 f32 x1
1113.91 0.99 DVE L991 SCALAR_TENSOR_TENSOR prob_rows<-masked,prob_rows 128x512 f16<-128x512 f32 x1
```

(744 - 686) x 512 = 30 us, 1.9 us per batch for the 4 forecast. That VectorE with two SBUF inputs is stopped by GpSimd agrees in kind with the Trainium skill, page "SBUF — State Buffer", section "Who interferes with whom". In e17 they are (790 - 686) x 512 = 53 us, 3.3 per batch, near the forecast. In the runs in the new order with the DMA the mean remainder lay anywhere between 728 and 820 ns, and so hid the worth of the slots in e5 and e6.

**The DMA: its duration right, its loop not.** 3.2 us to landing for the 3 forecast. The plain row of 2.5 us that the forecast stood on was of two loads only: all 64 of that size have a median of 4.3 us before and of 2.8 in the changed kernel, so the closeness is in part luck. The DMA's queue time is (0.457 x 2245 - 225) / 512 = 1.56 us per unit, between the bounds 0.8 and 4.7. The Trainium skill, page "VectorE: DVE Perf Modes", section "The three transpose paths", with its 1309 ns per block gave an estimated 10.5 us per unit; the measurement decides against adding blocks up. That such DMAs are as fast as regular ones (the Trainium skill, page "Advanced Engine Details and Errata", section "X-Bar Transpose (TRN2)") holds here for the landing, 3.2 beside 2.8 us for a plain 256 KB load in the same trace. It does not hold for the queue's share, twice the 0.8 us worked out for the plain load.

The second step that failed is "so the loop is covered". The forecast counted what waits for the DMA, and put at nothing what the DMA itself waits for: the context of the unit three before, which stands in TensorE's list. Unit 31's DMA was issued 3.2 us after its remainder for this. ScalarE's copy waited 71.9 us for DMAs in all, and two more slots of each kind were worth 37 us (e1 to e11). The bare DMA at the end, forecast at 0.6 us, showed as 4.0 us per batch, from this slot and from the places of two contexts in the list.

**adj_b, agrees.** The stretch behind attention is 36.4 us, forecast 38.4, before 40.2. The first masked scores come 3.5 us after the first scores, before 1.5, so that up to them 39.9 us stand against 41.7: the 1.8 us less that were forecast. No run tried this part alone. (A slip without effect: in rival 3, 2.9 x 32 is 92.8, not 92.6.)

**What is shown of the cause:** that the DMA's duration isn't it (e7 beside e6), that the second pair of score banks alone gives 71 us (e18), that more slots of all three kinds give 52 (e14), 37 of them perhaps from the DMA's slots (e1 to e11), and that all this with the exchange gives 103. These overlap and don't add up. That they are one loop, TensorE and VectorE each idle while the other makes up, is my reading of the waits. Open: the last 17 us, for which the stops behind GpSimd, 53 us of VectorE's time in e17, are an untried candidate; and what the clock is worth by itself, since whatever raised it also took TensorE's time (nothing in e1 and e16, some 7.5 us in e19, 38 in e12).

## What to carry to other kernels

Before taking work off the bound engine, ask what the next one is fed through: count the buffers between the two, who gives each back and where that stands in the lists, for a share of 93% needs depth as well as work. When work leaves an engine, look at what it leaves free; here two PSUM banks, given to the scores, were worth 71 us. A slot given back by the instruction just ahead on the same engine is a wait of its own. And when an edit of buffer counts changes nothing, look whether another cost moved against it: here 37 us of slots lay under 39 us of stops.

## What was not expected of the hardware

- TensorE's granted clock depends on its own work: 0.940 with transposes, 0.848 without, 0.927 with as many that compute nothing (e1), 0.94 with twice as many (e4).
- A transposing DMA of 256 KB held the issuing queue 1.23 us by the median (1231 to 3477 ns) and moved (589984 - 49312) / 512 = 1056 packets per unit, so one per row of 128 numbers and 32 more. Plain loads beside them landed neither later nor sooner as a rule: 1 MB of `adjT_f` after 5.8 us for 5.4 before, of `adj_b` after 6.3 for 6.9.
- VectorE's wait for its own preceding instruction took 23.7 / 110 = 0.215 us each.
- Remainders with both inputs in SBUF: all 60 that took over 750 ns in the changed kernel overlap a GpSimd instruction in time. Before, with one input in PSUM, 90 remainders overlapped one and none took over 693 ns.
